# Picks of the first step issued together, layer 1's weights loaded first, and one more split tile per step, three low parts on POOL

### What does this kernel compute?

```python
e = jnp.stack([tbl_0[ids[:, 0]], ..., tbl_31[ids[:, 31]]], axis=1)      # (2048, 32 fields, 32)
# three layers on x = e; h = x at first
z = jnp.einsum('bhd,bmd,ohm->bod', h, x, W.reshape(O, H, F))
z = jax.nn.relu(z + b[None, :, None])       # O = 128, 128, 1
h, direct = (z[:, :half, :], z[:, half:, :])  # the last layer is all direct
# directs are joined and summed over the 32; then a small dense tower
h = jnp.maximum(h @ W_top1 + b_top1, 0.0)   # input 145 wide, 512 out
h = jnp.maximum(h @ W_top2 + b_top2, 0.0)   # 256 out
y = h @ W_top3
```

### What does the change do?

Layer 1's tile 6 becomes CUT in the steps from the fourth on, so ten of the sixteen tiles are split there instead of nine. POOL's three low parts are now those of tiles 2, 4 and 6; tile 0's is VectorE's. The sums of the direct outputs on ScalarE begin one unit later. The fourth pick of x is issued before the first unit, and the last four picks directly after layer 0 of the first step. Layer 1's weights are loaded in four parts at the start of SP's list, instead of in one after the first gathers. `wf_low` takes the place of a part of `raw`.

```diff
--- before.py
+++ after.py
@@ -52,7 +52,7 @@
             (11, 1, PLAIN),
             (4, 1, CUT), (12, 1, PLAIN), (5, 1, PLAIN), (13, 1, PLAIN), (6, 1, PLAIN), (14, 1, CUT),
             (7, 1, PLAIN), (15, 1, CUT))
-L1_UNITS = ((0, 1, CUT), (1, 1, PLAIN), (2, 1, CUT), (3, 1, PLAIN), (4, 1, CUT), (5, 1, PLAIN), (6, 1, PLAIN),
+L1_UNITS = ((0, 1, CUT), (1, 1, PLAIN), (2, 1, CUT), (3, 1, PLAIN), (4, 1, CUT), (5, 1, PLAIN), (6, 1, CUT),
             (7, 1, PLAIN),
             (14, 1, CUT), (15, 1, CUT), (12, 1, PLAIN), (13, 1, PLAIN),
             (8, 1, CUT), (9, 1, CUT), (10, 1, CUT), (11, 1, CUT))
@@ -102,6 +102,7 @@
 N_RING = 2 * P + 32
 WARM_UP = 12
 PACE = 2
+W1_PARTS = 4
 
 B_0, B_1, B_2, B_T1, B_T2, B_W3 = 0, 1, 2, 3, 7, 9
 N_BIAS = 11
@@ -150,12 +151,12 @@
     RING, NRAW, NGATH = [8, 4], 3, 4
     BY_ACT = R.index(ROWS) + 1
     CUTS = [q for q in range(len(SEQ)) if KIND[q] == CUT]
-    OF_POOL = [SEQ[q][0] == 1 and SEQ[q][1] >= BY_ACT and SEQ[q][2] < NX for q in CUTS]
+    OF_POOL = [SEQ[q][0] == 1 and SEQ[q][1] >= BY_ACT and 0 < SEQ[q][2] < NX for q in CUTS]
 
     LOW_AFTER = 1
     ACT_Z0, ACT_DIRECT = 3, [2, 2, 4]
     ACT_Z1 = [3, 5] + [5] * (STEPS - 2)
-    ACT_SUM = [6, 6] + [6] * (STEPS - 2)
+    ACT_SUM = [6, 6] + [7] * (STEPS - 2)
     ACT_R = [7, 10] + [15] * (STEPS - 2)
     CHUNKS = [rows // J for rows in R]
     PE_G, PE_S = [3, 5] + [4] * (STEPS - 2), [5, 7] + [9] * (STEPS - 2)
@@ -204,7 +205,6 @@
         wf = sb("wf", [P, 2, O])
         wf_b = sb("wf_b", [P, 2, O])
         wf_high = sb("wf_high", [P, O], f32r)
-        wf_low = sb("wf_low", [P, O])
         wf_part = sb("wf_part", [P, 2, O])
         w_fold = sb("w_fold", [P, 2, O], f32r)
         r2 = wf[:, :, :].rearrange("p a o -> p (a o)")
@@ -224,6 +224,7 @@
             return select_x[:, j, (k - 1) * J:(k - 1) * J + P] if k else select_y[:, j, :]
 
         ring_sb = direct[:, 1, 0:N_RING]
+        wf_low = raw[:, NRAW - 1, 0:O]
 
         h1 = plain[:, 0, 0:M1 * batch].rearrange("p (m c) -> p m c", m=M1)
         h2 = plain[:, 1, 0:M2 * batch].rearrange("p (m c) -> p m c", m=M2)
@@ -366,7 +367,9 @@
             sp.dma_start(ids_sb[:, :], ids).then_inc(ids_in, 16)
             for to, src in ((const_sb[:, :], const), (bias_sb[:, :], bias)):
                 sp.dma_start(to, src).then_inc(small_in, 16)
-
+            for t in range(0, N1, N1 // W1_PARTS):
+                tiles = slice(t, t + N1 // W1_PARTS)
+                sp.dma_start(w1_sb[:, tiles, :], w1[:, tiles, :]).then_inc(w1_in, 16)
 
             def store_fields(s):
                 slot = s % 2
@@ -415,9 +418,6 @@
                 for i in range(NEAR, NX, 2):
                     load_x_pair(s, i)
 
-            sp.wait_ge(gathered_first, 16 * PACE)
-            sp.wait_ge(gathered[0], 16 * (GROUPS[0] - PACE))
-            sp.dma_start(w1_sb[:, :, :], w1).then_inc(w1_in, 16)
             for s in range(STEPS):
                 if s + 1 < STEPS:
                     store_fields(s + 1)
@@ -513,7 +513,7 @@
             for i in range(NEAR):
                 act.wait_ge(selected, i + 2)
                 nc.scalar.activation(x_tiles(0, i, 1), X_SELECTED[i], ACT.Copy).then_inc(x_selected, 1)
-            act.wait_ge(w1_in, 16)
+            act.wait_ge(w1_in, 16 * W1_PARTS)
             for k, t in enumerate(CUT_TILES):
                 nc.scalar.activation(w_high[:, k, :], w1_sb[:, t, :], ACT.Copy).then_inc(w_cut, 1)
             act.wait_ge(small_in, 32)
@@ -687,11 +687,11 @@
 
             dve.wait_ge(wf_step, 2)
             dve.wait_ge(small_in, 32)
-            nc.vector.tensor_tensor(wf_low[:, :], wf_part[:, 0, :], wf_high[:, :].bitcast(f32), ALU.subtract)\
+            nc.vector.tensor_tensor(wf_low, wf_part[:, 0, :], wf_high[:, :].bitcast(f32), ALU.subtract)\
                 .then_inc(wf_step, 1)
             dve.wait_ge(wf_step, 3)
             for b in range(2):
-                nc.vector.tensor_scalar(wf_part[:, b, :], wf_low[:, :],
+                nc.vector.tensor_scalar(wf_part[:, b, :], wf_low,
                                         const_sb[:, C_FOLD + 2 * b + 1:C_FOLD + 2 * b + 2], None, ALU.mult)\
                     .then_inc(wf_step, 1)
             dve.wait_ge(wf_step, 5)
@@ -1035,21 +1035,17 @@
             select(1, X_SELECTED[0])
             select(2, X_SELECTED[1])
             select(3, X_SELECTED[2])
+            select(4, X_SELECTED[3])
             pe.wait_ge(w0_ready, 3)
             for q in range(END_OF_SEQ):
                 if q < len(SEQ):
                     if q == END[0][0] + 1:
-                        pe.wait_ge(w1_in, 16)
+                        pe.wait_ge(w1_in, 16 * W1_PARTS)
                         pe.wait_ge(w_ready, NCUT)
                     unit(q)
-                    if q + 4 <= NEAR:
-                        select(q + 4, X_SELECTED[q + 3])
                     if q == END[0][0]:
                         pe.wait_ge(x_selected, NEAR)
-                        for k in range(NEAR + 1, NEAR + 3):
-                            select(k, X_SELECTED[k - 1])
-                    if q == END[0][0] + 3:
-                        for k in range(NEAR + 3, N_SELECT):
+                        for k in range(NEAR + 1, N_SELECT):
                             select(k, X_SELECTED[k - 1])
                 for s in range(STEPS - 1):
                     if q == END[1][s] + PE_G[s]:
```

### What does the profiler show before the change?

How to read it: one execution, slowest core, us unless ns; L and a number is a source line. 1 busy time by engine, 2 the same in 40 slices (tenths; PEclk the granted TensorE clock), 3 DMA queues, 4 the chain that set the end, 5 groups by cost and what they waited for, 6 DMA issues and landing times.

```text
span 311.7 us, 3541 instructions; the slowest of 8 cores (306.9 to 311.7 us)
## 1 busy us (share of the span) xinstructions
PE 301.0 (97%) x1008; PEld 176.5 (57%) x1008; DVE 267.5 (86%) x277; ACT 193.4 (62%) x624; POOL 141.2 (45%) x105
## 2 busy tenths in 40 slices
PE   5878999999999999999999999999999999999997
PEld 4744554445555654665457635655466545755676
DVE  2349799978999889999989998999989998998971
ACT  1046078388446783949665893859394975678632
POOL 4663048881585748355845678280014400460000
PEclk9979999999999999999999999999999999999999
DMA  6449309279756952897459741994089204500000
GB/s 132 145 126 267 125 18 309 80 180 277 258 172 204 308 200 99 252 323 217 138 146 281 237 142 64 297 297 147 0 233 305 70 0 150 188 0 2 0 0 2
DMA packets 16742, 49.81 MB, mean 160 GB/s; under 512 B 3073, under 2 KB 8466, under 8 KB 13010
## 3 DMA queue, kind: packets, MB, share of 16 engines
q1 hardware_dynamic: 12898, 44.45, 44.7%
q0 software_dynamic: 3104, 4.20, 7.0%
q10 hardware_dynamic: 720, 0.93, 1.3%
HBM read 43.48 MB, written 2.95 MB: 149 GB/s over the span
## 4 chain that ended last, share of the span: by engine, by line
PE 71%; DVE 10%; issue 6%; POOL 4%; ACT 4%; another core or an unknown queue 2%; DMA 2%; DVEq 0%
PE Z_even L924 28%; PE Z L924 18%; PE Z_odd L924 15%; DVE low L778 5%; DVE raw L769 4%; POOL low L473 4%; ACT high L531 3%; PE GS L939 2%; PE GS L948 1%; PE Z_even L967 1%; PE Z L895 1%; PE GS L1029 1%; DMA ids_sb<-ids 1%; DMA gath<-table,rows_sb 1%
## 5 line engine op out<-in xcount | busy, mean ns | idle before, releaser
L485 POOL DMA_INDIRECT gath<-table,rows_sb x64 | 88.3, 1380 | 55.6 <-DVE v L791 20.7
L531 ACT ACTIVATE high<-raw 128x1024 fp32r<-128x1024 f32 (+2 forms) x72 | 72.3, 1004 | 54.1 <-DVE raw L769 51.9
L924 PE MATMUL Z_even<-plain,w_sb 128*128 128x512 f32 x148 | 67.1, 593 | 0.8 <-issue 0.8
L924 PE MATMUL Z<-plain,w_sb 128*128 128x512 f32 x128 | 60.2, 604 | 3.2 <-DVE plain L769 3.2
L778 DVE TENSOR_TENSOR low<-raw,high 128x1024 fp32r<-128x1024 f32 x46 | 56.2, 1222 | 8.2 <-ACT high L531 8.2
L473 POOL TENSOR_TENSOR low<-raw,high 128x1024 fp32r<-128x1024 f32 x18 | 42.7, 2390 | 23.7 <-ACT high L531 23.7
L924 PE MATMUL Z_odd<-plain,w_sb 128*128 128x512 f32 x108 | 48.8, 592 | 0.0
L605 ACT ACTIVATE direct<-direct 128x32 f32<-128x32 f32 x224 | 47.6, 214 | 0.6
L924 PEld LDWEIGHTS Z_even<-plain,w_sb 128*128 128x128 f32 x148 | 27.7, 189 | 29.0 <-issue 26.6
L605 ACT ACTIVATION_READ_ACCUMULATOR direct<-direct 128x1 f32 x224 | 41.7, 186 | 0.0
L924 PEld LDWEIGHTS Z<-plain,w_sb 128*128 128x128 f32 x128 | 23.8, 192 | 29.3 <-issue 28.6
(11 more groups left out here) (94 smaller groups left out, 371.7 us busy)
## 6 DMA issues: line engine op xcount, KB each, us to landing
xs<-fields_scratch SPq DMA_DIRECT2D x14, 1024.0 KB
xh<-fields_scratch SPq DMA_DIRECT2D x14, 1024.0 KB, 10.4
y<-fields_scratch SPq DMA_DIRECT2D x7, 512.0 KB
xf<-fields_scratch SPq DMA_DIRECT2D x7, 512.0 KB
fields_scratch<-gath SPq DMA_DIRECT2D x21, 128.0 KB
hs<-hs POOLq DMA_DIRECT2D x6, 256.0 KB, 8.5
hs<-hs POOLq DMA_DIRECT2D x12, 128.0 KB, 10.0
gath<-table,rows_sb POOLq DMA_INDIRECT x64
```

Source lines behind the costliest of these rows:

```text
L485: nc.gpsimd.indirect_dma_start(gath[:, slot, g * D:(g + 1) * D], None, table, bass.IndirectOffsetOnAxis(rows_sb[:, at:at + 1], 0))\
L531: nc.scalar.activation(to, src, ACT.Copy).then_inc(high_done, 1)
L924: last = nc.tensor.matmul(Z[:, cols], weights, features[:, cols], start=(at + k == 0), stop=end and k == len(passes) - 1)
```

### How fast was the old version?

| | |
|---|---|
| time, median of 3 runs | 314.31 us (314.23 to 316.24) |
| profiled execution, its own time | 313.5 us |
| its span, slowest core | 311.7 us (cores 306.9 to 311.7) |
| TensorE matmul busy | 301.0 us, 97% |
| VectorE busy | 267.5 us, 86% |
| ScalarE busy | 193.4 us, 62% |
| POOL busy | 141.2 us, 45% |
| granted TensorE clock, cores | 0.995 to 1.000 |

### What was expected?

Steady steps were taken as bound by a loop from layer 0's products through ScalarE and VectorE to a low part, then TensorE, every 34.06 us. 314.3 minus 3.0 (head) plus 3.8 (steady) gave 315.1 us, range 310.8 to 318.6.

### What happened to the run time?

The edit cost 0.93% of the run time.

The changed kernel takes 317.29 us (median of 13 runs) against 314.31 us of the kernel before: the ratio is 1.0093, 95% interval 1.0063 to 1.0122, so it is slower by a little under 1%. The profiled execution spans 315.5 us on its slowest core, core 3, against 311.7 us on core 1 before; rows and windows of a profile are those of its slowest core unless another is named.

A forecast was written before the change was run, and what follows sets the result against it.

The forecast's parts named there:

- The head: Start of the kernel: early weights and a pulled-forward fourth pick, 6.5 us gained and 3.5 us given back, minus 3.0.
- The path: Steady steps: VectorE makes tile 0's low part before tile 2's product, so tile 2's split and POOL's subtraction come 1.13 us later.
- the steady loss of 3.8 us: Steady steps: five wait, six save 0.31 us each on TensorE; 5.65 minus 1.86 is plus 3.8 us.
- 3.5 us of gain: Head: ScalarE's first copy starts at 16.15 us, 3.5 us after its pick finished at 12.69; early weights leave that stretch.
- 3.5 us given back: Head: early weights share the time to 8 us, already 0.55 busy, with layer 0's weights and gathers; 3.5 us lost.
- the fourth copy: Head: ScalarE waits 3.65 us for the fourth pick; pulled forward, about 3 us of that goes.
- Split or plain: Steady steps: tile 6 costs TensorE 1.41 us split against 1.72 us plain, 0.31 us back per step.

The follow-up runs named there:

- the head alone: Changed kernel with its steady part put back: only layer 1's weights first and picks pulled together, units and low parts as before; 310.40 us, ratio 0.9864.
- a seventh low part that stood behind tile 7: Changed kernel with POOL on tiles 0, 2, 4 as before the change and tile 6's low part on VectorE; 311.67 and 310.53 us.

### Why the prediction held, and which step of it failed

**The main cause.** The kernel is slower because tile 0's low part went from POOL to VectorE, ahead of tile 2's product, on the path that sets the length of a step. It lengthens that path, and it fills VectorE, so that a collision with POOL costs time as well. With only that subtraction put back on POOL the kernel took 311.2 us instead of 317.3. The head of the change by itself is a gain, 310.4 against 314.4 us; the steady steps lose more than that.

**The path.** The forecast was that VectorE, which issues a tile every 1.13 us there, would bring tile 2's product, split and POOL subtraction 1.13 us later, with TensorE already waiting for it, and that the split of tile 6 would give back 0.31 us. The changed kernel shows the wait, 1.27 us for POOL's low part of tile 2 and 0.57 us for VectorE's of tile 0, where there was 0.28 us in all. With POOL's subtraction for tile 6 cut to 32 columns, and so nothing but this path left of the loss, a step took 34.86 us; 34.08 + 1.13 - 0.31 is 34.90. This step of the forecast held, in mechanism and nearly in size: on its slowest core that kernel is 4.2 us longer in the steady part than the one with the head alone (3.3 us over five steps, 0.9 us behind them), against 3.8 forecast. One detail was off: before the change TensorE did not wait at tile 2's low part but came to it at 208.62 us, just as it was ready (208.57), and the delay counted in full for that reason.

**The step that failed: the steady loss of 3.8 us was too small.** It was 6.8 us by the spans (315.5 us, against 308.7 us with the head alone). What was missing is a collision of POOL with VectorE, which the forecast put at nothing. POOL's third subtraction moved from tile 0 to tile 6, and so from under products that read one factor from PSUM to under products that read both from SBUF. A product of 0.68 us then took 2.51 us and POOL's 2.38 us became 3.41 us. VectorE went from 32.05 us of work in 34.10 to 35.34 in 35.40: its spare time, about 2 us a step, was eaten by 1.13 us of added work and 1.83 us of standing. 32.05 + 1.13 + 1.83 is 35.01 us, and most steps took 34.9 to 35.1 us; one in which VectorE had 32.49 us of work before took 35.4. So VectorE's own work now sets the length of a step, a little above the 34.86 us of the path. With POOL's subtraction for tile 6 cut to 32 columns, and VectorE no longer blocked, the kernel took 315.6 us instead of 317.3. That is 1.7 us less, but its slowest core came 0.8 us later into the steady part (layer 0's sum of the fourth step at 87.93 us against 87.17). Over the five steps after that row it took 173.98 us, the changed kernel 176.37 us and the head alone 170.65 us. So the collision is 2.4 to 2.5 us of the 6.8, the longer path 4.2 us, and 0.1 us comes from the head. Of the collision's part 1.5 us fell in one step, 36.37 us long against 34.87, which is long on three of the eight cores. On these VectorE had stood idle for 0.75 to 1.18 us ahead of layer 0's products, and with no spare time that wait came on top. With POOL's subtraction cut short a core with such a wait, 0.76 us, had its usual step of 34.86 us. What VectorE waited for there, no trace names.

In most steps the collision costs time only together with VectorE's added work. With tile 0's low part back on POOL one VectorE product was still blocked in every step, and most steps took 33.7 to 34.3 us, about as long as before (34.07); only the two on the slowest core in which VectorE had also stood idle ahead of layer 0 took 34.8 and 35.1 us.

**The head.** It was forecast at minus 3.0 us and measured alone at minus 4.0 by the times, 3.0 by the spans. That the number agrees is luck in good part, since the reasons did not hold as given. The forecast read the late start of ScalarE's first copy (16.15 us) as the work of the weights' transfer and counted 3.5 us of gain for it. With the weights long landed and the DMA at 0.12 the first copy stood at 17.09 us. It counted 3.5 us given back, for which no row gave a size. On core 3, the slowest after, the picks start 1.1 us later than on the same core before (12.92 against 11.79), and the fourth copy, for which about 3 us were counted, 1.55 us earlier (18.53 against 20.08). The late first copy also belongs to some cores only: before the change it came at 16.15 and 16.52 us on three cores of the first die and between 13.04 and 13.59 us on the four of the second. What holds it there isn't shown by any of the runs.

A part of the gain has a reason that the forecast didn't have, TensorE's clock. On the slowest core before the change TensorE stood idle for 3.21 us in the head, and its granted clock was then 0.50, the 1.2 GHz level, from 18 to 21 us. A core with the same late first copy and a clock of 1.00 ended 1.7 us earlier (310.0 against 311.7 us). At full clock the slowest core would have been the one at 310.4 us, an estimate that puts 1.3 of the 3.0 us of span on the clock. With the head alone changed, the clock stayed at 1.00 on all cores in the profiled execution, and the median span went from 310.2 to 308.1 us on the first die and stayed at 307.1 us on the second. In 10 of 11 further executions of the kernel before, the slowest core is one with a mean granted clock below 1 (0.984 to 0.995); with the head alone changed it is in two of four. The change doesn't rule such a fall out: on core 5 of the changed kernel TensorE waited 2.73 us for gathered rows, and its clock was 0.50 from 14 to 16 us.

**Split or plain.** That a split tile is cheaper for TensorE was right (busy time 301.0 to 298.5 us), but TensorE had ceased to be what ends a step. With the head, the tenth split tile and four subtractions on POOL the kernel took 311.2 us, with the head alone 310.4: the split brought nothing that can be seen in the time. In the steps it shows a little, 33.7 to 34.3 us against 34.07 on a core without a long step, and long steps of 34.8 and 35.1 us on the slowest core take it back.

**The range.** Forecast were 315.1 us and a range of 310.8 to 318.6; measured were 317.29 us. The change was given as within 1% as likeliest, and it came out at 0.93% more. The range, nearly 4 us to each side, covers a gain as well as a loss; the forecast change was plus 0.8 us and the measured one plus 3.0. The sum missed by 2.2 us: the steady part lost 3.0 us more than forecast, most of it by the collision, and by the times the head gained 1.0 us more.

### What carries over to other kernels?

When a step is a loop over several engines, ask of a moved instruction not which engine has idle time, but what stands behind it in that engine's order: 1.13 us ahead of a tile that reached TensorE just in time made a step 0.8 us longer (34.86 against 34.08), nearly its full length once the 0.31 us that the split saves is added, while a seventh low part that stood behind tile 7, even with a wait of 1.22 us, made it 0.3 us longer (34.42). Before giving POOL another subtraction, look at which VectorE products it will lie under and where their factors are; moving it by a few tiles turned two free engines into two that block each other. Look at the room of the engine that gets blocked: VectorE at 94% stood a block of 1.8 us in most steps without loss, and with 1.13 us more to do it did not. And compare a core with itself before and after, and its clock too: a slowest core can be slowest for a clock that fell in the first 25 us.

### What did the runs show of the hardware that was not expected?

- A VectorE product of 128x512 with both factors in SBUF took 2.51 us instead of 0.68 while POOL subtracted 128x1024 from SBUF, and POOL's took 3.41 instead of 2.38 us when it began under such a product. A product with one factor in PSUM between the two kept its 0.41 us. This fits the Trainium skill's account of one party at a time (SBUF — State Buffer, "Who interferes with whom").
- On one core of the kernel before, TensorE stood idle for 3.21 us, and its granted clock was 0.50 for about 3 us after it took up work again. The core ended 1.7 us after one with the same head at a clock of 1.00.
- A short subtraction of POOL looks longer than it is: 32 columns took 1.29 us where 1024 took 2.37 us. But it began under the same VectorE product that made the full subtraction 1.03 us longer (3.41 us), which leaves an estimate of 0.26 us for the work; on another core one such row took 0.83 us. This row is from the kernel with the short low part:

```profile
212.75 1.29 POOL L473 TENSOR_TENSOR low<-raw,high 128x32 fp32r<-128x32 f32 x1 [1.04 <-ACT high L531]
```

- The first 25 us differ between cores far more than the steady part does: the first step's hidden rows start between 20.32 and 25.10 us on the eight cores before the change, and between 21.21 and 23.24 us with the head changed.
